# Small vectors first on ScalarE's DMA queue, a dummy silu, a later tanh, and a feed-forward weight split in halves

**Profiler page.** One profiled execution on the slowest core, in us unless ns is written; L12 is line 12 of the kernel. 1 busy time (PEld: TensorE's weight loads), 2 busy tenths in 40 slices (PEclk: granted clock), 3 DMA queues, 4 the chain that ended last, 5 costly groups with the idle time before them and its releaser, 6 DMA issues.

```text
span 201.2 us, 3816 instructions
## 1 busy us (share of the span) xinstructions
PE 165.0 (82%) x1092; PEld 144.3 (72%) x1093; DVE 103.8 (52%) x306; ACT 106.6 (53%) x292; POOL 86.9 (43%) x91
## 2 busy tenths in 40 slices
PE   6569699899999996977953689999999999999300
PEld 6449497699998985866933558998888788988200
DVE  1575916769757999999555021332232322332013
ACT  2256836975077886693541025666556466666200
POOL 4313892947404535865877101233133232333302
PEclk9958999999999999999995858999999999999955
DMA  5699999999980000100111120111111111110045
GB/s 164 171 345 391 339 177 188 187 180 122 196 254 5 0 0 0 30 30 2 43 40 53 49 57 0 43 46 40 39 53 42 31 40 35 48 35 0 3 153 159
DMA packets 23831, 19.04 MB, mean 95 GB/s; under 512 B 3158, under 2 KB 19955, under 8 KB 23814
## 3 DMA queue, kind: packets, MB, share of 16 engines
q1 hardware_dynamic: 22112, 16.63, 37.1%
q0 software_dynamic: 1248, 2.12, 3.4%
q10 hardware_dynamic: 453, 0.08, 0.2%
HBM read 11.45 MB, written 7.82 MB: 96 GB/s over the span
## 4 chain that ended last, share of the span: by engine, by line
PE 60%; DVE 17%; DMA 8%; issue 5%; POOL 4%; ACT 3%; DVEq 1%; ACTq 1%; SPq 0%; POOLq 0%
PE bank L1285 11%; PE bank L1002 10%; PE bank L1005 9%; PE bank L1003 8%; PE bank L1273 6%; PE bank L1222 4%; PE bank L1074 4%; PE bank L1148 3%; DMA gates<-in_g_ffn_dram 3%; POOL dispatched L466 3%; DVE nM L792 3%; DMA PR<-returned 2%; DVE PR L802 2%; DVE RS L808 2%; PE bank L1134 2%
## 5 line engine op out<-in xcount | busy, mean ns | idle before, releaser
L502 POOL DMA_INDIRECT returned<-WS x23 | 22.5, 978 | 56.7 <-ACT WS L682 56.7
L980 DVE TENSOR_TENSOR HC<-SG,bank 128x256 f32<-128x256 f32 x46 | 17.3, 417 | 48.5 <-ACT SG L666 42.5
L1285 PE MATMUL bank<-W,HC 128*128 x184 | 24.6, 276 | 0.8 <-ACT HC L672 0.8
L447 POOL TENSOR_TENSOR PR<-PR,RI 128x1232 f32<-128x1232 f32 (+1 forms) x8 | 17.5, 2188 | 17.7 <-DVE RI L810 17.6
L1285 PEld LDWEIGHTS bank<-W,HC 128*128 128x128 f32 x184 | 22.4, 191 | 3.5 <-issue 1.7
L1002 PE MATMUL bank<-W_hi,XT_hi 128*128 x46 | 21.4, 465 | 0.8 <-DVE XT_lo L969 0.8
L1148 PE MATMUL bank<-VO,early 128*128 128x128 f32 (+1 forms) x160 | 20.2, 276 | 0.0
L1148 PEld LDWEIGHTS bank<-VO,early 128*128 128x128 f32 (+1 forms) x160 | 18.9, 192 | 0.0
L1005 PE MATMUL bank<-W_lo,XT_hi 128*128 x46 | 18.8, 409 | 0.0
L1003 PE MATMUL bank<-W_hi,XT_lo 128*128 x46 | 18.7, 407 | 0.0
L597 ACT ACTIVATE early<-bank 128x384 f32<-128x384 f32 (+2 forms) x24 | 11.3, 490 | 13.6 <-PE bank L1134 13.0
(11 more groups left out here) (161 smaller groups left out, 361.5 us busy)
## 6 DMA issues: line engine op xcount, KB each, us to landing
dispatched<-padrow SPq DMA_DIRECT2D x1, 2340.0 KB, 33.6
dispatched<-padrow SPq DMA_DIRECT2D x1, 2275.0 KB, 19.0
W<-in_L_ffn_w_dram SPq DMA_DIRECT2D x2, 1024.0 KB, 10.1
WS<-dispatched SPq DMA_DIRECT2D x23, 65.0 KB, 1.8
WS<-in_L_ffn_w_dram SPq DMA_DIRECT2D x2, 512.0 KB, 6.4
VO<-in_L_ffn_w_dram SPq DMA_DIRECT2D x2, 512.0 KB, 11.0
PR<-returned SPq DMA_DIRECT2D x4, 256.0 KB, 3.5
X<-in_x_dram SPq DMA_DIRECT2D x2, 256.0 KB, 5.2
```

Of the source, the lines that this page charges most:

```text
L447: nc.gpsimd.tensor_tensor(v, v, RI[:, u, h0:H].unsqueeze(2).to_broadcast([P, H - h0, J]), ALU.mult).then_inc(probs_ready, 1)
L502: gp.indirect_dma_start(returned[:, :], bass.IndirectOffsetOnAxis(RT[:, k, D:D + 1].bitcast(U32), 0), YO[:, k, :], None, bounds_check=RETU ...
L980: nc.vector.tensor_tensor(HH[:, u, cs], SG[:, u, cs], UP[u][:, cs], ALU.mult).then_inc(he_ready, 1)
L1285: last = nc.tensor.matmul(DP[:, 0:D], HT[:, u, c, :], W2[:, bass.ds(e, 1), c * P:(c + 1) * P].rearrange("p a f -> p (a f)"), start=c == 0, ...
```

**Old kernel.**

| What | Value |
|---|---|
| Time before, median of 3 runs | 202.73 us (200.94 to 203.21) |
| Span of the profiled execution | 201.2 us (its time outside the profiler is not among those recorded) |
| TensorE (PE) busy | 165.0 us, 82% |
| ScalarE (ACT) busy | 106.6 us, 53% |
| VectorE (DVE) busy | 103.8 us, 52% |
| GpSimd (POOL) busy | 86.9 us, 43% |
| Chain that ended last, by engine | PE 60%, DVE 17%, DMA 8%, issue 5% |

**Task.**

```python
xn = layer_norm(layernorm(x), ln_g, ln_b)          # cross-attention block
cn = layer_norm(context, cln_g, cln_b)
q, (k, v) = xn @ Wq, split(cn @ Wkv)
out = softmax(q k^T / sqrt(DH)) v @ Wo
h, gate = split(xn @ Wff1)
x = x + tanh(g_xattn) * (out + (silu(gate) * h) @ Wff2)
y = layernorm(x)                                   # mixture of experts, top 2 of 8
x = x + tanh(g_ffn) * sum_e combine_e * ((silu(y @ w1_e) * (y @ w3_e)) @ w2_e)
```

**Change tried.** The layer-norm vectors move from the sync engine's queue to ScalarE's, ln_g and ln_b ahead of the context, cln_g and cln_b behind it, with a semaphore of their own. ScalarE's program opens with a silu of one element; the tanh stands behind the first real silu. The weight's split is made in two halves, each with half of the gate's and half of the other columns. The rounded high half of the normalised x is written by ScalarE from the transposes, ahead of the unrounded one, where VectorE copied it before. Five products that nothing reads follow the first transposes on TensorE.

```diff
+        def f1_part(v, h):
+            return v.rearrange("p (w q c) -> p w q c", w=2, c=P)[:, :, 2 * h:2 * h + 2, :]
...
 sync:
-            for n, v in enumerate((ln_g, ln_b, cln_g, cln_b)):
-                sp.dma_start(lng[:, n:n + 1], v.rearrange("(p a) -> p a", a=1)).then_inc(ld_vec, 16)
...
 scalar:
+            for n, v in enumerate((ln_g, ln_b)):
+                act.dma_start(lng[:, n:n + 1], v.rearrange("(p a) -> p a", a=1)).then_inc(ld_vec, 16)
             act.dma_start(CTX[:, :, :], ctx_in.rearrange("b j d -> j b d")).then_inc(ld_ctx, 16)
+            for n, v in enumerate((cln_g, cln_b)):
+                act.dma_start(lng[:, n + 2:n + 3], v.rearrange("(p a) -> p a", a=1)).then_inc(ld_cvec, 16)
             for n, v in enumerate((g_xattn, g_ffn)):
                 act.dma_start(gates[:, n:n + 1], v.partition_broadcast(P)).then_inc(ld_gate, 16)
-            act.wait_ge(ld_gate, 32)
-            nc.scalar.activation(tg[:, :], gates[:, :], ACT.Tanh).then_inc(tg_ready, 1)
+            act.wait_ge(consts, 1)
+            nc.scalar.activation(SG[:, 0, 0:1], half[:, 0:1], ACT.Silu)
             act.wait_ge(ld_f1, 16)
-            nc.scalar.activation(F1_hi[:, :], F1, ACT.Copy).then_inc(f1hi_ready, 1)
-            act.wait_ge(ld_vec, 64)
+            for h in range(2):
+                nc.scalar.activation(f1_part(F1_hi[:, :], h), f1_part(F1, h), ACT.Copy).then_inc(f1hi_ready, 1)
+            act.wait_ge(ld_vec, 32)
...
                 act.wait_ge(xT_ready, b + 1)
+                hi = xnT_hi[:, PER_BATCH * b:PER_BATCH * (b + 1), :].rearrange("p t c -> p (t c)")
+                nc.scalar.activation(hi, XP[:, :], ACT.Identity, bias=lng[:, 1:2],
+                                     scale=lng[:, 0:1]).then_inc(xn_hi_ready, 1)
                 nc.scalar.activation(XN[:, b, :], XP[:, :], ACT.Identity, bias=lng[:, 1:2],
                                      scale=lng[:, 0:1]).then_inc(xn_ready, 1)
...
                 if j == 0:
+                    act.wait_ge(ld_gate, 32)
+                    nc.scalar.activation(tg[:, :], gates[:, :], ACT.Tanh).then_inc(tg_ready, 1)
+                    act.wait_ge(ld_cvec, 32)
                     act.wait_ge(cT_ready, 1)
...
 vector:
-                nc.vector.tensor_copy(hi, XN[:, b, :]).then_inc(xn_hi_ready, 1)
...
-            dve.wait_ge(f1hi_ready, 1)
-            nc.vector.tensor_tensor(F1_lo[:, :], F1, F1_hi[:, :].bitcast(F32), ALU.subtract).then_inc(f1_split, 1)
+            for h in range(2):
+                dve.wait_ge(f1hi_ready, h + 1)
+                nc.vector.tensor_tensor(f1_part(F1_lo[:, :], h), f1_part(F1, h), f1_part(F1_hi[:, :], h).bitcast(F32),
+                                        ALU.subtract).then_inc(f1_split, 1)
...
-            dve.wait_ge(tg_ready, 1)
             def add_ff(b):
+                dve.wait_ge(tg_ready, 1)
...
 tensor:
             def gate_up(j):
                 b, c = divmod(j, FF // P)
+                if c == 2:
+                    pe.wait_ge(f1_split, 2)
...
             transpose_xhat(0)
+            keep_clock(5)
             pe.wait_ge(f1_split, 1)
             gate_up(0)
```

More of the change, by code:

```diff
@@ L229, in gated_block_kernel @@
         ld_ctx, ld_wkv, ld_vec, ld_gate = sem("ld_ctx"), sem("ld_wkv"), sem("ld_vec"), sem("ld_gate")
+        ld_cvec = sem("ld_cvec")
         ld_wq, ld_wo, ld_f1, ld_f2, ld_gw = sem("ld_wq"), sem("ld_wo"), sem("ld_f1"), sem("ld_f2"), sem("ld_gw")
```

**Outcome.** The kernel now needs 2.7% less time.

| | Before | After |
|---|---|---|
| Median time | 202.63 us (200.94 to 203.21, 4 executions) | 196.64 us (195.99 to 197.38, 4 executions) |
| Span of the profiled execution | 201.2 us | 195.2 us (its own time: 196.97 us) |
| Mean granted clock of TensorE in it | 0.923 | 0.947 |
| TensorE busy | 165.0 us | 163.8 us |

The change makes the kernel faster: ratio 0.9729, 95% interval 0.9671 to 0.9786.

A forecast was written before the change was run, and what follows sets the result against it. Up to about 40 us one chain of loads, ScalarE, VectorE and TensorE was taken to bind, not any engine's throughput. Terms 2.3 + 2.2 - 1.1 - 0.5 + 0.5 = 3.4 us gave 199.3 us, range 197.3 to 201.6.

The forecast's parts named there:

- The overlap: VectorE's low half of batch 1, 2.92 us against POOL's work, may come before that work: about 0.5 us more gain.
- The other terms: Earlier first product 2.3 us, clock 2.2 us, less 1.1 for the third product's wait and 0.5 for the later context.
- The first product: First feed-forward product at about 9.7 us, 2.3 us earlier: transposes at 8.71, one 0.78 us activation, a handoff.
- up to 0.5: Opening: context transfer issued 0.9 us later on its queue, a loss of up to 0.5 us.
- The clock: TensorE's half clock until about 16.5 us should mostly go; 4.4 us at half speed cost 2.2 us.
- the wait of the third product: Third feed-forward product now waits for the second activation and the subtraction: a loss of about 1.1 us.
- the tanh evicts silu's table: Two more 1.28 us loads between first silu and context activation; ends at 203.5 us; slower by over 1%: 0.05.
- Which the later chain passes on: The chain behind the opening passes on the summed gain of 3.4 us.

**Why the prediction was right about the direction and wrong about the size.**

The forecast was 199.3 us, 3.4 less than before, with 197.3 as its lower bound; the kernel took 196.64. The main cause of the outcome is the opening, which ends 4.2 us earlier (first attention scores at 33.77 us in place of 37.96). With unused TensorE work of 4.4 us put behind the opening, the changed kernel took 201.57 us, a ratio of 0.997 to the kernel before with an interval of 0.9924 to 1.0015: with the opening's lead undone, no gain is left that the interval tells from zero. The opening's largest single step is an overlap of VectorE and GpSimd that the change removes.

The two profiled executions differ by 6.0 us, 2.6 more than the forecast's sum, and two steps of it failed. The overlap, put at about 0.5 us, was worth 1.7. The experts' loop, from which the sum expected nothing, brought 1.8. The other terms came to 2.55 in place of 2.9. With the overlap alone mended the forecast would have been 198.1 us, inside its range; the loop's share carried the time below it.

These lines of the kernel before show the overlap (the second is the second of the two instructions in the first, from a view that begins at 24 us):

```profile
21.00 5.19 POOL L439 TENSOR_TENSOR W_lo<-WS,W_hi 128x1024 fp32r<-128x1024 f32 x2 [4.00 <-ACT W_hi L540]
...
23.34 2.85 POOL L439 TENSOR_TENSOR W_lo<-WS,W_hi 128x1024 fp32r<-128x1024 f32 x1
23.86 0.67 DVE L775 TENSOR_TENSOR HC<-SG,bank 128x512 f32<-128x512 f32 x1
...
24.68 0.47 PE L1002 MATMUL bank<-xnT_hi,F_hi 128*128 128x512 f32 x1 [1.71 <-DVE HC L775]
```

- **The overlap on batch 1, forecast at about 0.5 us, measured 1.7: the first step that failed.** The prediction had seen that VectorE's subtraction took 2.92 us "against POOL's work" and that it might come before that work, but priced no wait of TensorE for VectorE: the fifth turn needs a product (HC) that stands behind the subtraction in VectorE's program, and TensorE stood idle 1.71 us for it. GpSimd's subtraction started at 21.00 us and gave way to its next one at 23.34; VectorE's, started at 21.02, ended at 23.94, 0.6 us behind that, as if it had waited for all of the first and then run its usual 0.69 us. In the change ScalarE writes the rounded half, VectorE loses one copy of 0.42 us from its path, gets ahead of GpSimd and takes 0.69 us. The same move holds GpSimd back: ScalarE's added activation of 0.78 us stands ahead of the copy that GpSimd waits for, so GpSimd started 1.02 us behind VectorE's preceding product (HC) in place of 0.35. ScalarE writing the rounded half, alone on the kernel before, took 199.56 us against 202.41; with VectorE's copy put back in the changed kernel it took 199.69 in place of 196.64, with the 2.92 us and 1.73 us of idle TensorE back. And the kernel before with one useless copy of 0.83 us on ScalarE, which makes GpSimd start behind VectorE's subtraction, took 200.27 against 202.5. These medians hold up to 1.2 us of the loop's share told below; the 1.7 us are read between the second turn and the fifth. The Trainium skill, "SBUF — State Buffer", section "Who interferes with whom", says that a VectorE instruction with two inputs in SBUF and a GpSimd instruction that reads SBUF exclude each other, and that the one that starts second waits for the first to finish. The traces agree, with 2.92 us behind GpSimd and 0.69 us ahead of it.
- **The first product, forecast 2.3 us earlier at 9.7, came 1.31 us earlier at 10.73.** The mechanism was right: the weight's copy began at 6.79 us when the weight had landed, not at 8.76 behind the gates' tanh. But the context, moved behind ln_g and ln_b on ScalarE's queue, landed only at 6.99 us. It held up VectorE's normalisation of x and with it the first transposes by 1.0 us; the prediction allowed "up to 0.5". With the context's transfer issued first the third product started at 11.08 us in place of 12.04, and the kernel took 195.29 us. What the later tanh is worth by itself was not run.
- **The clock, forecast at 2.2 us less 1.1 for the wait of the third product, was right.** From the first product to the second turn TensorE took 3.52 us where it took 4.76, 1.24 less against the 1.1 forecast; it stood idle 0.60 us ahead of the third product. From the third product on, granted 1.00 in place of 0.50, it took 2.21 us where it took 3.56: 1.35 us. Without the five unused products the clock fell to 0.62 and 0.53 in the two stretches after 10 us, and that piece took 3.25 us again. The Trainium skill, "TensorE: Matmul & The Clock Gate", Part 1, section "What's actually happening", says that the clock follows how busy TensorE has lately been. These runs agree: the same feed-forward products were granted 0.62 and 0.53 behind 1.02 us of idle time, and 1.00 with the unused products in its place.
- **That the tanh evicts silu's table, the prediction's way to a slower kernel, did not happen.** The tanh took 0.19 us at 13.07 us; between the load at 4.94 us and the first exp of the attention there was no other table load.
- **"Which the later chain passes on": the second step that failed, a term put at nothing.** 4.25 us of lead did reach the experts' loop, but from there on the profiled executions differ by another 1.8 us, 1.2 of them in the first three slots (10.47 us before, 9.26 after). The lines below show these two stretches. With the same 39 matrix products in both, TensorE was granted a mean clock of 0.68 before and 0.82 after and was busy 9.36 us in place of 8.15: the 1.2 us are its clock. By these means it spent 6.7 us of the stretch at 0.50 in place of 3.3. The 1.2 us do not belong to the change's code: the kernel before with the useless copy took 9.27 us at 0.82. Nor, in one trace, to the time of arrival: the delayed kernel arrived as late as the kernel before and took 9.53 us at 0.82. The two traces with the slow subtraction, of the kernel before and of the changed kernel with VectorE's copy put back, show 0.68 with 10.47 and 10.42 us, the six without it 0.82 with 9.26 to 9.53. With one trace for each kernel, whether that is chance, and what kept the clock low for longer in those two, stays open; so do the 0.5 us behind the fourth slot. The profiled execution of the kernel before, at a mean clock of 0.923 over its whole length, was also not a typical one: 5 of 25 other executions lay that low, 14 at 0.935 to 0.937 and 6 at 0.943.

The first three slots of the loop, before and after: us; PE, PEld, DVE, ACT, POOL busy (instructions); granted clock; DMA.

```profile
115.58:126.05 10.47, 9.36 (x39) 7.42 (x40) 2.25 (x8) 4.18 (x9) 0.81 (x1) 0.68 0.14 30
111.33:120.59 9.26, 8.15 (x39) 6.51 (x40) 2.25 (x8) 4.19 (x10) 0.80 (x1) 0.82 0.16 37
```

**What to carry to other kernels.**

When an instruction takes four times as long as its twin elsewhere in the same trace, look at what the other engines started just before it, and price the wait of whoever needs its result, not its own length. Here GpSimd's start 0.02 us ahead was enough to make VectorE wait for all of GpSimd's instruction; taking an operation off the engine that must go first, or even holding the other one back with added work, made the kernel faster. And when several transfers share a queue, put first the one whose reader stands in front of the critical work in that reader's program: here 0.9 us of queue order on the context cost 1.0 us at the first transposes. Before a gain far behind the changed code is put down to the change, compare the granted clock over the same products in both traces: here 1.2 us came with 0.82 in place of 0.68, in code that was the same.

**What the runs showed of the hardware that was not expected.**

- VectorE's subtraction of 128x512 took 0.69 us alone and 2.92 us when GpSimd's subtraction had started 0.02 us earlier, the same to the hundredth in both kernels in which that happened. In the kernel before GpSimd's next subtraction, which VectorE's ran into, took 2.85 us where its later ones took 2.35 to 2.39.
- The kernel before spreads more than any of the others: its 25 executions of one session fell into 200.26 to 200.82 and 202.2 to 203.82 us with nothing between, at partly equal mean clocks (0.936 occurs in both groups); a later session had some between as well. The kernel with ScalarE writing the high half alone stayed within 198.88 to 199.85. Whether the two groups are executions in which VectorE or GpSimd came first can't be said from the one trace of it.
